# A graph layer over 128 small graphs: VectorE copies u into the third chunk's PSUM buffer, in place of four matmuls of TensorE

## The chip, the cores and the metric

The kernel runs on one core of one Trainium2 chip. The metric is the device time of one execution in microseconds (us). All times of the trace come from one profiled execution.

## What is computed

There are B = 128 graphs with N = 128 nodes each; x is (128, 128, 64), adj is (128, 128, 128), and the hidden width H is 192. The reference, cut to what matters:

```python
mask = (adj > 0.0)
W1a, W1b = W1[:F], W1[F:]
xj_proj = x @ W1a
diff = x[:, :, None, :] - x[:, None, :, :]
h = relu(xj_proj[:, :, None, :] + diff @ W1b + b1)
hm = einsum('bjkh,bjk->bjh', h, mask)
deg = sum(mask, axis=-1)
y = hm @ W2 + deg[..., None] * b2
out = layernorm(x + y)
```

The bracket splits into u_j + v_k, with u = x (W1a + W1b) + b1 and v = -x W1b. So for each node j the kernel needs the sum of relu(u_j + v_k) over its neighbours k only. About a quarter of the entries of adj are positive, so a node has some 30 neighbours.

## The kernel before, in words

Work goes in batches of G = 4 graphs, 32 of them; the first two and the last two are unrolled, and a loop of 14 passes runs two batches at a time (`for_batches`). Below, the first to fourth graph of a batch are those with gi = 0 to 3.

**Chunks.** The neighbours of a node are numbered (slots), and a chunk holds CS = 4 slots of every node. A graph has C = 9 chunks. VectorE makes one-hot matrices `pick` (bf16, slots by `tensor_scalar is_equal` on `slot`, line 638); TensorE multiplies them by v, kept as two f16 parts in `uv`, which gathers v_k of each slot into a PSUM buffer of 128 x 4 x 192 f32 (`add_v`, line 889, eight matmuls a chunk). There are three such buffers, D0 to D2, and chunk c uses D[c % 3].

**How u gets into a buffer.** Three ways exist. For the chunks of SET = (0, 1, 4, 6, 8) ScalarE writes u, broadcast over the four slots, into the buffer ahead of the matmuls (`set_u`, line 397). For those of KEPT = (3, 5) the buffer keeps what the chunk three before left there, and the pick matrix is the difference of the two (`less_kept`, line 645). For chunk 2, and for chunk LANES = 7 with a matrix of its own (`lane`), TensorE adds u by four matmuls of 128 x 384 (`add_u`, line 880).

**What leaves a buffer.** Chunks 1, 3, 5, 7 go through ScalarE's relu into SBUF (`take_relu`, line 404), and GpSimd adds them up (lines 331 to 354). Chunks 0, 2, 4, 6, 8 go through VectorE, which takes the relu and adds to `run` in one operation (`sum_chunk`, `add_relu`, line 655). The surplus of unfilled slots is taken off in the sum of chunk 0 by `empty` (ScalarE, line 427).

**Beside the chunks** TensorE, in program order: `transpose_x` of the next graph behind chunk 1, `project_back` of the graph two before behind chunk 2 (lines 873 to 875), `project` of the next graph behind chunk 3 (line 849), `take_high` behind chunk 5 (line 854), and `transpose_sum` of the graph before behind chunk 8 (lines 863, 865). ScalarE: `copy_x_t`, `high_part` (uv, u), `low_part`, `copy_h_t`, `deviation` and `normalise`. VectorE, for the next batch: the mask, counts and slots in the first and second graph, lanes in the second and third, picks at the places of PICK_AT; `pick_lanes` (line 631) in the first graph, and `number_lane_slots` (line 627) at the end of the fourth.

**Order.** Every engine's order is written out by hand, and all waits are semaphores: D_ready (chunk done), sum_done and relu_done (buffer read), u_set (u written), picked (pick matrices), low_done and u_done (uv and u ready). At the end of each graph VectorE and TensorE load a number and branch (`beyond`): more than 9 chunks' worth of neighbours would be handled there (`spill`), which these data do not need.

```python
                elif c - 3 in BY_ACT:
                    pe.wait_ge(relu_done, NA * b + BY_ACT.index(c - 3) + 1)
                else:
                    wait(pe, sum_done, ND * b)
                if c == LANES:
                    add_u(d, q, lane[p][:, gi])
                elif c not in SET + KEPT:
                    add_u(d, q, ident_b[:])
```

## Time and profile before

| | us |
|---|---|
| median of 3 runs (lowest, highest) | 1636.19 (1635.21, 1636.81) |
| the profiled execution, device time | 1638.32 |
| its span in the trace | 1636.6 |
| TensorE busy, matmuls / weight loads | 1463.2 / 1228.8 |
| ScalarE busy | 1306.1 |
| VectorE busy | 1226.9 |
| GpSimd busy | 1220.8 |
| granted TensorE clock, mean | 0.99 of full |

The busy time of the matmuls counts each to its modelled end, so that pipelined ones overlap; the pitch from one group of matmuls to the next is the better price. DMA moves 19.7 MB in all and is busy for some 5% of the span.

### The profile page before, as it was taken

The numbers are of one execution on the slowest core, as the hardware profiler recorded it, in microseconds if no ns is written. First come the engines' busy times: TensorE is split into PE (matmuls) and PEld (weight loads), VectorE is DVE, ScalarE is ACT, GpSimd is POOL, SyncE is SP. The second block draws the span as 40 slices with busy tenths as digits, with TensorE's granted clock in tenths as the row PEclk, the third lists the DMA queues.
The fourth block names the chain that finished last, engine by engine and source line by source line (L and its number), as shares of the span: only waits on it lengthen the run. The fifth ranks groups of instructions, "written<-read, shape, count | busy, mean of one in ns | idle before, by whom it ended". The sixth has DMA issues, their size and how long they took to land.

```text
span 1636.6 us, 44599 instructions
## 1 busy us (share of the span) xinstructions
PE 1463.2 (89%) x13674; PEld 1228.8 (75%) x13767; DVE 1226.9 (75%) x2067; ACT 1306.1 (80%) x2529; POOL 1220.8 (75%) x1233
## 2 busy tenths in 40 slices
PE   5998989989898998989989899898989989899897
PEld 3777777777777787777777777777777777777776
DVE  6787767777786877777877777787867777778673
ACT  3888878878787887878878888787887878788686
POOL 2777867777787787777868778786876778678676
PEclk9999999999999999999999999999999999999898
DMA  1000000000000000000000000000000000000000
GB/s 30 7 14 12 14 14 13 8 10 14 14 14 15 7 11 14 14 14 7 14 10 14 14 14 7 11 14 14 14 11 11 10 14 14 14 7 11 7 5 6
DMA packets 52795, 19.74 MB, mean 12 GB/s; under 512 B 36099, under 2 KB 52612, under 8 KB 52612
## 3 DMA queue, kind: packets, MB, share of 16 engines
q1 hardware_dynamic: 52612, 16.94, 4.1%
q8 instruction: 159, 2.61, 0.7%
q14 instruction: 24, 0.20, 0.0%
HBM read 12.73 MB, written 4.19 MB: 10 GB/s over the span
## 4 chain that ended last, share of the span: by engine, by line
PE 50%; ACT 30%; issue 16%; DVE 2%; ACTq 1%; POOL 1%; SPq 0%; DMA 0%; POOLq 0%; DVEq 0%
PE D L889 26%; ACT relu L404 14%; PE D L880 7%; ACT D L397 5%; ACT uv L420 3%; PE pv L873 3%; PE pv L874 3%; ACT uv L415 3%; PE pa L865 3%; PE pv L875 2%; ACT empty L427 2%; PE pa L849 1%; ACT scrap L437 1%; PE pa L863 1%; ACT lane_t L381 1%
## 5 line engine op out<-in xcount | busy, mean ns | idle before, releaser
L889 PE MATMUL D<-uv,pick 128*128 128x192 f16 x9216 | 932.1, 247 | 80.0 <-ACT D L397 42.9
L889 PEld LDWEIGHTS D<-uv,pick 128*128 128x128 bf16 x9216 | 775.7, 99 | 200.9 <-issue 81.7
L655 DVE SCALAR_TENSOR_TENSOR run<-D,run 128x768 f32<-128x768 f32 x512 | 487.8, 953 | 199.8 <-PE D L889 199.7
L404 ACT ACTIVATE relu<-D 128x768 f32<-128x768 f32 x512 | 413.1, 807 | 259.4 <-PE D L889 259.2
L397 ACT ACTIVATE D<-u 128x768 f32<-128x768 f32 x640 | 519.6, 812 | 36.0 <-DVE run L655 13.7
L331 POOL TENSOR_TENSOR total<-relu 128x384 f32<-128x384 f32 x256 | 269.0, 1071 | 247.7 <-ACT relu L404 246.3
L337 POOL TENSOR_TENSOR total<-total,relu 128x384 f32<-128x384 f32 x256 | 284.6, 1132 | 46.4 <-ACT relu L404 43.7
L638 DVE TENSOR_SCALAR pick<-slot 128x2048 bf16<-128x2048 bf16 x256 | 234.6, 918 | 0.0
L655 DVE SCALAR_TENSOR_TENSOR run<-D,empty 128x768 f32<-128x768 f32 x128 | 122.6, 958 | 92.1 <-PE D L889 33.9
L352 POOL TENSOR_TENSOR half<-half,run 128x384 f32<-128x384 f32 x128 | 183.8, 1436 | 10.0
L344 POOL TENSOR_TENSOR half_l<-relu 128x384 f32<-128x384 f32 x128 | 127.8, 998 | 66.9 <-ACT relu L404 66.9
L339 POOL TENSOR_TENSOR half<-total 128x384 f32<-128x384 f32 x128 | 149.3, 1166 | 10.0
L865 PE MATMUL pa<-lane_t,half_l 128*96 128x128 f32 x1024 | 147.6, 274 | 0.0
L350 POOL TENSOR_TENSOR half<-half,run 128x384 f32<-128x384 f32 x128 | 127.7, 998 | 3.8 <-issue 3.6
L865 PEld LDWEIGHTS pa<-lane_t,half_l 128*96 128x96 f32 x1024 | 126.6, 164 | 0.9
L849 PE MATMUL pa<-w_uv,x_t 65*128 65x384 f32 x256 | 108.8, 507 | 0.8 <-ACT x_t L409 0.8
L880 PE MATMUL D<-uv,ident_b 128*128 128x384 f16 x512 | 106.8, 332 | 0.0
L880 PE MATMUL D<-uv,lane 128*128 128x384 f16 x512 | 105.1, 328 | 1.5 <-DVE run L655 1.5
L645 DVE TENSOR_TENSOR pick<-pick 128x2048 bf16<-128x2048 bf16 x64 | 93.3, 1457 | 0.0
L676 DVE RECIPROCAL rstd<-std 128x1 f32<-128x1 f32 x128 | 20.7, 162 | 92.8 <-ACT std L440 92.8
L354 POOL TENSOR_TENSOR acc<-half 128x192 f32<-128x192 f32 x128 | 76.2, 595 | 10.0
L863 PE MATMUL pa<-ident,acc 128*97 128x128 f32 x256 | 70.5, 275 | 4.2 <-POOL acc L354 2.5
(135 smaller groups left out, 1667.2 us busy)
## 6 DMA issues: line engine op xcount, KB each, us to landing
adj_in<-in_adj_dram SPq DMA_DIRECT2D x32, 256.0 KB, 2.9
x_in<-in_x_dram SPq DMA_DIRECT2D x32, 128.0 KB, 2.2
out_dram<-y SPq DMA_DIRECT2D x128, 32.0 KB, 1.4
w1a<-in_L_gnn_W_dram SPq DMA_DIRECT2D x1, 48.0 KB
w1b<-in_L_gnn_W_dram SPq DMA_DIRECT2D x1, 48.0 KB
w_top<-in_L_gnn_W_dram SPq DMA_DIRECT2D x1, 24.0 KB
w_low<-in_L_gnn_W_dram SPq DMA_DIRECT2D x1, 24.0 KB
w_uv<-in_L_gnn_b_dram SPq DMA_DIRECT2D x1, 0.8 KB
```

What stands on the lines that cost most here:

```text
L331: nc.gpsimd.tensor_tensor(total[:, part], relu[:, 0, part], relu[:, 1, part], ALU.add).then_inc(added, 1)
L337: nc.gpsimd.tensor_tensor(total[:, part], total[:, part], relu[:, 2, part], ALU.add).then_inc(added, 1)
L339: nc.gpsimd.tensor_tensor(half[:], total[:, 0:2], total[:, 2:4], ALU.add).then_inc(added, 1)
L344: nc.gpsimd.tensor_tensor(half_l[q][:], relu[:, 3, 0:2], relu[:, 3, 2:4], ALU.add).then_inc(added, 1)
L352: nc.gpsimd.tensor_tensor(half[:], half[:], run[q][:, 2:4], ALU.add).then_inc(added, 1)
L397: nc.scalar.activation(D[buffer(c)][:, :, 0:H], u[q][:].unsqueeze(1).to_broadcast([P, CS, H]), ACT.Copy).then_inc(u_set, 1)
L404: nc.scalar.activation(relu[:, k], D[buffer(c)][:, :, 0:H], ACT.Relu).then_inc(relu_done, 1)
L638: nc.vector.tensor_scalar(pick[p][:, CS * c:CS * c + CS], slot[p][:], float(CS * GROUP[c] + 1), None, ALU.is_equal).then_inc(picked, 1)
L655: return nc.vector.scalar_tensor_tensor(out=run[q][:], in0=D[buffer(c)][:, :, 0:H], scalar=0.0, in1=with_, op0=ALU.max, op1=op)
L865: last = pe.matmul(pa[0:HH, t * N:(t + 1) * N], half_l[q][:, s, t * HH:(t + 1) * HH], back, start=False, stop=s == 1, skip_group_check=True)
L880: pe.matmul(d[:, PER_BANK * k:PER_BANK * (k + 1), 0:H], whose, uv[q][:, t, 0:H].unsqueeze(1).to_broadcast([P, PER_BANK, H]), start=t == 0, ...
L889: last = pe.matmul(d[:, PER_BANK * k + s, 0:H], one_hot, uv[q][:, t, H:2 * H], start=False, stop=not alone and s == PER_BANK - 1 and t == ...
```

## The change

Chunk 2 (PUT) joins the chunks whose buffer holds u ahead of the matmuls, and VectorE writes it, behind its sum of chunk 8 of the graph before and behind the branch. The buffer was last read by that very sum. Beside that: ScalarE's `empty_slots` moves from ahead of `deviation` to behind `copy_h_t`; VectorE's `number_lane_slots` moves behind the branch and the copy; TensorE waits for pick matrices in the first graph of a batch only; ScalarE's write of u waits for the copy that last read that buffer; o_acc starts at 1, so that waits on it are always on a positive value; the first turn of the spill loops is no longer unrolled; a third buffer is opened by zero matmuls at the start. The diff, cut:

```diff
+    PUT = 2
...
+        u_put = sem("u_put")
...
-                pool.wait_ge(o_acc, OC * (b + 1))
+                pool.wait_ge(o_acc, OC * (b + 1) + 1)
...
                 nc.scalar.activation(uv[q][:, 0, 0:2 * H], pa[:, 0:2 * H], ACT.Copy).then_inc(high_done, 1)
+                wait(act, u_put, b - 1)
                 nc.scalar.activation(u[q][:], pa[:, 0:H], ACT.Copy).then_inc(u_done, 1)
...
-                    if more:
-                        empty_slots(b + 1, 1 - q, p_next, gi_next, n if gi_next else n + 1)
                     if known_above(b, 1):
                         deviation(b - 2, q)
                     if more:
...
                         set_u(b + 1, 1 - q, 1)
                     if after:
                         copy_h_t(b - 1)
+                    if more:
+                        empty_slots(b + 1, 1 - q, p_next, gi_next, n if gi_next else n + 1)
                     if known_above(b, 1):
                         normalise(b - 2, q)
...
+            def put_u(b, q):
+
+                dve.wait_ge(u_done, b + 1)
+                wait(dve, sum_done, ND * b)
+                dve.wait_ge(o_acc, OC * b + 1)
+                nc.vector.tensor_copy(D[buffer(PUT)][:, :, 0:H],
+                                      u[q][:].unsqueeze(1).to_broadcast([P, CS, H])).then_inc(u_put, 1)
+
...
-            for step in PICK_ORDER[:7]:
+            for step in PICK_ORDER[:3]:
+                pick_next(0, 0, step)
+            put_u(0, 0)
+            for step in PICK_ORDER[3:7]:
                 pick_next(0, 0, step)
...
-                        if later and (gi, c) == (3, 8):
-                            number_lane_slots(n + 1)
...
                     beyond(b, q, p, gi)
+                    if among(1, b, B):
+                        put_u(b + 1, 1 - q)
+                    if later and gi == 3:
+                        number_lane_slots(n + 1)
...
                 d = D[buffer(c)]
-                if c == LANES:
+                if gi == 0 and c == LANES:
                     pe.wait_ge(lanes_picked, n + 1)
-                else:
+                elif gi == 0:
                     pe.wait_ge(picked, PICKS * n + picks_for(c))
...
+                elif c == PUT:
+                    pe.wait_ge(u_put, b + 1)
                 elif c - 3 in BY_DVE:
...
-                else:
-                    wait(pe, sum_done, ND * b)
                 if c == LANES:
                     add_u(d, q, lane[p][:, gi])
-                elif c not in SET + KEPT:
-                    add_u(d, q, ident_b[:])
-                return add_v(d, q, p, gi, CS * c, c in SET + KEPT)
+                return add_v(d, q, p, gi, CS * c, c != LANES)
...
-            for c in range(2):
+            for c in range(3):
```

How the change moves instructions, at three places. The first is TensorE in the loop, chunk 2 of a graph. Before:

```order
L845 MATMUL pa<-ident,x_in0 65x128 [waits x_in_s0,low_done,h_t_done]
L880 MATMUL D2<-uv0,ident_b 128x2x192 [waits sum_done,picked]
L880 MATMUL D2<-uv0,ident_b 128x2x192 x3
L889 MATMUL D2<-uv0,pick0 128x192 x8
L873 MATMUL pv<-centre,x_t0 128x64 [waits z_done,h_t_done,lane_done]
```

Now:

```order
L861 MATMUL pa<-ident,x_in0 65x128 [waits x_in_s0,low_done,h_t_done]
L905 MATMUL D2<-uv0,pick0 128x192 [waits u_put]
L905 MATMUL D2<-uv0,pick0 128x192 x7
L889 MATMUL pv<-centre,x_t0 128x64 [waits z_done,h_t_done,lane_done]
```

The four matmuls that brought u into D2 are gone, and the first of the eight others waits for u_put.

The second is ScalarE at the end of the third graph, from its write of `uv`'s low part to `y`. Before:

```order
L420 ACTIVATE uv1<-pa 128x384 [waits rest_ready]
L381 ACTIVATE lane_t1<-pv 128x512 [waits h_t_ready,lane_t_ready]
L18 ISA [waits placed,u_done]
L427 ACTIVATE empty<-u1,fewer0 128x192 [waits sum_done]
L437 ACTIVATE scrap,sq_sum<-z0 128x64 [waits z_done]
L440 ACTIVATE std<-sq_sum,eps 128x1 [waits rstd_done,sq_done]
L18 REGISTER_ALU [waits u_done]
L397 ACTIVATE D0<-u1 128x4x192 [waits sum_done]
...
L397 ACTIVATE D1<-u1 128x4x192 [waits relu_done]
L432 ACTIVATE h_t<-pa 97x256 [waits y_ready,h_t_ready]
L18 REGISTER_ALU [waits rstd_done]
L445 ACTIVATE y<-z0,rstd 128x64 [waits out_s0]
```

Now:

```order
L423 ACTIVATE uv1<-pa 128x384 [waits rest_ready]
L383 ACTIVATE lane_t1<-pv 128x512 [waits h_t_ready,lane_t_ready]
L440 ACTIVATE scrap,sq_sum<-z0 128x64 [waits z_done]
L443 ACTIVATE std<-sq_sum,eps 128x1 [waits rstd_done,sq_done]
L18 ISA [waits u_done]
L399 ACTIVATE D0<-u1 128x4x192 [waits sum_done]
...
L399 ACTIVATE D1<-u1 128x4x192 [waits relu_done]
L435 ACTIVATE h_t<-pa 97x256 [waits y_ready,h_t_ready]
L18 REGISTER_ALU [waits placed,u_done]
L430 ACTIVATE empty<-u1,fewer0 128x192 [waits sum_done]
L18 REGISTER_ALU [waits rstd_done]
L448 ACTIVATE y<-z0,rstd 128x64 [waits out_s0]
```

`empty` stood ahead of both writes of u into D0 and D1 and stands behind them now.

The third is VectorE around the end of the fourth graph and the loop's back edge, from the last sum to the sum of chunk 0 of the next graph. Before:

```order
L655 SCALAR_TENSOR_TENSOR run<-D,run 128x768 [waits sum_done]
L627 TENSOR_TENSOR slot_l<-pv,mask_l 128x512 [waits mask_l_done,rank_l_ready]
L691 TENSOR_LOAD lanes_i
L691 ISA x2
L692 COMPARE_AND_BRANCH
...
L220 COMPARE_AND_BRANCH
L655 SCALAR_TENSOR_TENSOR run<-D,empty 128x768 [waits added,empty_done,D_ready]
L631 TENSOR_TENSOR pick<-slot_l,slot_ones 128x2048 [waits slot_l_done]
```

Now:

```order
L667 SCALAR_TENSOR_TENSOR run<-D,run 128x768 [waits sum_done]
L703 TENSOR_LOAD lanes_i
L703 ISA x2
L704 COMPARE_AND_BRANCH
...
L591 COPY D<-u 128x4x192 [waits o_acc]
L639 TENSOR_TENSOR slot_l<-pv,mask_l 128x512 [waits mask_l_done,rank_l_ready]
...
L222 COMPARE_AND_BRANCH
L667 SCALAR_TENSOR_TENSOR run<-D,empty 128x768 [waits added,empty_done,D_ready]
L643 TENSOR_TENSOR pick<-slot_l,slot_ones 128x2048 [waits slot_l_done]
```

The copy stands behind the branch, `slot_l` behind the copy, and the next graph's first sum behind both.

## Rows read from the trace of the kernel before

**Rows 1.** The page: the span, busy time of each engine, and the chain by engine.
```profile
span 1636.6 us, 44599 instructions
PE 1463.2 (89%) x13674; PEld 1228.8 (75%) x13767; DVE 1226.9 (75%) x2067; ACT 1306.1 (80%) x2529; POOL 1220.8 (75%) x1233
PE 50%; ACT 30%; issue 16%; DVE 2%; ACTq 1%; POOL 1%; SPq 0%; DMA 0%; POOLq 0%; DVEq 0%
```

**Rows 2.** The chain of waits, 841 to 878 us: start, duration, what.
```profile
841.26 1.49 PE D L889 x16
...
853.86 0.83 PE D L889 x8
854.70 0.11 PE pa L845
854.81 0.65 PE D L880 x4
...
857.07 0.68 PE D L889 x8
857.76 0.82 ACT relu L404
...
862.54 0.34 ACT empty L427
...
864.91 0.82 ACT D L397
865.78 0.83 PE D L889 x8
...
877.29 1.32 PE D L889 x16
```

**Rows 3.** Timeline, ScalarE and TensorE, third graph: start, duration, operation [idle before].
```profile
852.99 0.81 ACT L397 ACTIVATE D<-u 128x768 f32<-128x768 f32 x1
...
853.74 0.37 ACT L432 ACTIVATE h_t<-pa 97x256 f32<-97x256 f32 x1
...
854.01 0.34 ACT L445 ACTIVATE y<-z,rstd 128x64 f32<-128x64 f32 x1
...
854.73 0.81 ACT L404 ACTIVATE relu<-D 128x768 f32<-128x768 f32 x1 [0.39 <-PE D L889]
...
856.33 0.35 ACT L409 ACTIVATE x_t<-pa,scale 65x128 f32<-65x128 f32 x1
...
857.57 0.84 PE L849 MATMUL pa<-w_uv,x_t 65*128 65x384 f32 x2
857.76 0.81 ACT L404 ACTIVATE relu<-D 128x768 f32<-128x768 f32 x1 [1.09 <-PE D L889]
```

**Rows 4.** Timeline, fourth into first graph: VectorE, and one add of GpSimd.
```profile
876.37 0.94 DVE L655 SCALAR_TENSOR_TENSOR run<-D,run 128x768 f32<-128x768 f32 x1
877.23 0.68 DVE L627 TENSOR_TENSOR slot_l<-pv,mask_l 128x512 bf16<-128x512 f32 x1
878.18 0.96 DVE L655 SCALAR_TENSOR_TENSOR run<-D,empty 128x768 f32<-128x768 f32 x1 [0.28 <-PE D L889]
879.05 3.15 POOL L352 TENSOR_TENSOR half<-half,run 128x384 f32<-128x384 f32 x1
879.06 2.28 DVE L631 TENSOR_TENSOR pick<-slot_l,slot_ones 128x2048 bf16<-128x2048 bf16 x1
883.08 1.48 DVE L638 TENSOR_SCALAR pick<-slot 128x2048 bf16<-128x2048 bf16 x1
888.80 0.94 DVE L655 SCALAR_TENSOR_TENSOR run<-D,run 128x768 f32<-128x768 f32 x1
```

**Rows 5.** Timeline, end of the first graph: ScalarE's set_u, TensorE's chunks 0 and 1.
```profile
887.82 0.81 ACT L397 ACTIVATE D<-u 128x768 f32<-128x768 f32 x1 [0.50 <-DVE run L655]
889.61 1.49 PE L889 MATMUL D<-uv,pick 128*128 128x192 f16 x16
```

**Rows 6.** Timeline at three back edges, VectorE and TensorE.
```profile
131.30 0.96 DVE L655 SCALAR_TENSOR_TENSOR run<-D,empty 128x768 f32<-128x768 f32 x1 [2.30 <-POOL half L352]
828.72 1.49 PE L889 MATMUL D<-uv,pick 128*128 128x192 f16 x16 [2.48 <-issue]
...
928.10 1.49 PE L889 MATMUL D<-uv,pick 128*128 128x192 f16 x16 [2.46 <-issue]
```

**Rows 7.** Groups by line and shape: busy us, mean ns | idle before.
```profile
L655 DVE SCALAR_TENSOR_TENSOR run<-D,run 128x768 f32<-128x768 f32 x512 | 487.8, 953 | 199.8 <-PE D L889 199.7
L621 DVE TENSOR_SCALAR lane<-pv,node 128x512 bf16<-128x512 f32 x32 | 23.8, 743 | 3.3 <-PE pv L808 3.3
L566 DVE TENSOR_SCALAR mask<-adj_in 128x512 bf16<-128x512 f32 x32 | 15.7, 491 | 0.0
```

**Rows 8.** Timeline, end of the second graph: GpSimd's add, VectorE's pick and sums.
```profile
850.89 0.99 POOL L337 TENSOR_TENSOR total<-total,relu 128x384 f32<-128x384 f32 x1
851.64 0.79 DVE L638 TENSOR_SCALAR pick<-slot 128x2048 bf16<-128x2048 bf16 x1
852.36 0.94 DVE L655 SCALAR_TENSOR_TENSOR run<-D,run 128x768 f32<-128x768 f32 x1
853.49 0.96 DVE L655 SCALAR_TENSOR_TENSOR run<-D,empty 128x768 f32<-128x768 f32 x1 [0.19 <-POOL half L339]
```

**Rows 9.** The picks of line 638 (half of them): shortest, median, longest, ns.
```profile
L638 DVE TENSOR_SCALAR pick<-slot x256: 672/748/1523, 21.4 to 1584.2; 128x2048 bf16<-128x2048 bf16 x128
```

More of the change, by code:

```diff
@@ L510, in _ @@
         def _(dve):
+            nc.vector.sem_inc(o_acc, 1)
             dve.wait_ge(pool_const, CONSTS)
@@ L686, in spill @@
                 dve.wait_ge(o_D, OC * b + o + 1)
-                wait(dve, o_acc, OC * b + o)
+                dve.wait_ge(o_acc, OC * b + o + 1)
                 add_relu(C - 1, q, run[q][:]).then_inc(o_acc, 1)
@@ L695, in beyond @@
                                             -float(BASE), None, ALU.add).then_inc(o_step, 1)
-                    spill(b, q, p, gi, 0)
-                    with dve.Fori(1, OC) as o:
+                    with dve.Fori(0, OC) as o:
                         spill(b, q, p, gi, o)
@@ L908, in chunk @@
                     pe.wait_ge(relu_done, NA * b + BY_ACT.index(c - 3) + 1)
-                else:
-                    wait(pe, sum_done, ND * b)
                 if c == LANES:
                     add_u(d, q, lane[p][:, gi])
-                elif c not in SET + KEPT:
-                    add_u(d, q, ident_b[:])
-                return add_v(d, q, p, gi, CS * c, c in SET + KEPT)
+                return add_v(d, q, p, gi, CS * c, c != LANES)
             def spill(b, q, p, gi, o):
+                pe.wait_ge(sum_done, ND * (b + 1))
                 pe.wait_ge(o_pick, OC * b + o + 1)
-                wait(pe, o_acc, OC * b + o)
+                pe.wait_ge(o_acc, OC * b + o + 1)
                 add_u(D[buffer(C - 1)], q, ident_b[:])
@@ L925, in beyond @@
                 with nc.tensor.If(lanes > P):
-                    pe.wait_ge(sum_done, ND * (b + 1))
-                    spill(b, q, p, gi, 0)
-                    with pe.Fori(1, OC) as o:
+                    with pe.Fori(0, OC) as o:
                         spill(b, q, p, gi, o)
-                    pe.wait_ge(o_acc, OC * (b + 1))
+                    pe.wait_ge(o_acc, OC * (b + 1) + 1)
                 with nc.tensor.Else():
```

## The prediction

> **What bounds the kernel now.** I read the page first for the weight of each engine, then the chain of waits, then the timeline, to see which wait ends last at each place of a graph. The page gives TensorE 1463.2 us of 1636.6, ScalarE 1306.1, VectorE 1226.9 and GpSimd 1220.8, and the chain is half TensorE and nearly a third ScalarE [rows 1]. No engine is full, so the bound is a loop between engines. I call c1 the moment at which TensorE starts chunk 1 of a graph; where a row holds 16 matmuls from chunk 0 on, c1 is 0.66 behind its start. In the third graph of a batch (gi = 2) c1 is at 853.86 and that of the fourth at 865.78: 11.92 us. The chain [rows 2] shows the two halves of it. From c1 to ScalarE's relu of chunk 3 at 857.76 it is TensorE: 3.90 us, with the four add_u matmuls of chunk 2 (0.65) in it. From there to the next c1 it is ScalarE: 8.02 us without a gap, and `empty` (0.34) is a step of it. ScalarE had been idle for 1.09 us before that relu [rows 3], so it really waited for TensorE.
>
> Not every graph is bound so. The second graph (841.92 to 853.86, 11.94) is like the third [rows 2]. In the fourth TensorE itself is full after the relu (take_high, chunks 6 to 8, count_lane_slots, transposes), and `empty` is not on the path; the next c1 comes at 877.95, 12.17 later. In the first graph VectorE has pick_lanes (2.28), a pick of 1.48, the mask and the counts. From its sum of chunk 0 at 878.18 to that of chunk 8 at 888.80 it never rests [rows 4], and ScalarE sat idle 0.50 for its sum of chunk 6 before it could set u for chunk 0; TensorE gets c1 at 890.27, 12.09 after that first sum [rows 5]. At the loop's back edge TensorE idles 2.48 us with `issue` as its reason, once in two batches [rows 6].
>
> **What changes, part by part.** (1) *Four matmuls of 128x384 go*: 0.65 us of the chain per graph [rows 2]. (2) *ScalarE's `empty` goes behind set_u of chunk 1 and copy_h_t*: 0.34 off the 8.02. Behind set_u of chunk 1 ScalarE idles 0.39 before the next relu [rows 3]. h_t starts 0.75 behind set_u, y 0.27 later for 0.34 [rows 3]; with `empty` between them y ends 1.70 behind set_u, and the relu starts 1.74 behind it today, so the move costs nothing there. Were it later, x_t would be: it ends 2.82 after c1, and `project`, at 3.71 today and 3.06 then, leaves it 0.24 to spare. (3) *VectorE gets one copy of 128x768 f32 from SBUF into PSUM per graph.* No row writes PSUM from VectorE. Above, the nearest row is its sum of the same 768 elements from PSUM, 953 ns, started every 0.88 when back to back; below, the mask from f32 SBUF takes 491 ns for 512 elements, against 743 for 512 out of PSUM, so a fast form would be some 0.55 for 768 [rows 7]. The slow end is 743 / 512 x 768 = 1.11. I take 0.95 (0.88 of VectorE's time), since a PSUM operand made the 512 elements slow; 0.55 and 1.11 go into the range. The Trainium skill, VectorE: DVE Perf Modes, "The perf-mode tier table", says that with fp32 any PSUM operand holds the copy at one element a cycle; its cycle table would make this an estimated 0.93 us, and the sum the same within 3 us. (4) *The waits on `picked` leave TensorE's queue in three graphs of four*; they lie behind queued matmuls and had long been met: nothing. (5) *`number_lane_slots` goes behind the branch and the copy*, and chunk 0 of the fresh graph on VectorE waits behind both. project_back, which wants it, comes 1.4 us after c1: covered. (6) The wait of ScalarE's `u` on u_put is met eight chunks earlier. SP, its DMAs and GpSimd move nowhere; two more zero matmuls run once.
>
> **Second and third graph.** Does the copy come in time? Ahead of the third graph's c1 VectorE starts the last sum of the graph before 1.50 earlier (852.36), the next one 1.13 later, 0.19 of it the branch [rows 8], so the copy runs from 0.37 before c1 to 0.58 after; chunk 2 now wants it at 0.77. Then both parts count: 0.65 + 0.34 = 0.99. Sums of chunks 0, 2, 4 and 6 come up to 0.9 later than now and still before chunks 3, 5, 7 and set_u need them (0.2 spare at the least). But the pick ahead of the last sum meets GpSimd. Today GpSimd's add ends at 851.88 and the pick, started at 851.64, ends at 852.43, 0.55 behind it [rows 8]. GpSimd's adds hang on relu 5, whose distance to c1 shrinks by 0.34, so the pick ends 0.34 later and the copy is at chunk 2 about 0.2 late. Worth: 0.99 + 0.99 - 0.2 = 1.78 per batch.
>
> **Fourth and first graph, together.** c1 of the fourth to c1 of the second is 24.49 today (865.78 to 890.27) [rows 2, 5]. The last sum of the fourth starts as chunk 8 lands, 10.59 after c1 (876.37) [rows 4], and will at 9.94, 0.65 sooner. Then VectorE: sum 0.88, branch 0.19, copy 0.88, slot_l 0.69, so the first graph's sum of chunk 0 starts at 12.58 (12.40 now). The 12.09 from there stay, as they are VectorE's. Sum 24.67: 0.16 lost. TensorE's 0.65 twice is saved and waits it out: what is late next is set_u of chunk 0, behind the sum of chunk 6. At a back edge TensorE's stall covers the copy: 0.65 gained if VectorE's own restart is short, 0.35 if it is as long as the 2.1 us that the first edge allows (2.30 idle less the branch) [rows 6]; I take 0.45.
>
> **Sum.** A pass of the loop (two batches, 99.4 us from 828.72 to 928.10 [rows 6]): 2 x 1.78 - 0.16 + 0.45 = 3.85, times 14 = 54. Batches outside it: three with successors 3 x 1.6 = 4.8, the last, where VectorE prepares nothing, 4 x 0.99 = 4; start: +0.9 copy, -0.65. Together 62 us. The profiled execution took 1638.3 (span 1636.6, 1.7 around it), 2.1 above the median of 1636.2. 1638.3 - 62 = 1576, against the median **1574 us**, 3.8% less.
>
> **Rivals.**
> *B, VectorE is no bound* (0.16): all four graphs gain as their TensorE and ScalarE rows allow, 0.65 + 0.99 + 0.99 + 0.65 = 3.28 per batch, 105 us: 1531. For it: picks span 672 to 1523 ns [rows 9], and if the shifted first graph frees its pick of 1.48 it gains 0.8. Against: the unbroken VectorE row from 878.18.
> *C, VectorE late by collisions* (0.19): the copy itself works, but every graph's last pick runs into a GpSimd add (up to 1.0 us) and chunk 2 waits 0.3 to 0.7: 128 x 0.3 = 38 us given back, 1612; range 1598 to 1632. For it: pick_lanes and GpSimd's add of 3.15 us on the same stretch [rows 4]. The Trainium skill, SBUF — State Buffer, "Who interferes with whom", says that of a GpSimd operation and a VectorE one that uses both ports the one that starts first keeps them to its end and the other is blocked. By that the trace agrees: the pick ends 0.55 behind the add and the shortest pick takes 0.67 [rows 8, 9].
> *D, slower* (0.07): VectorE's write into PSUM is slow. The place is chunk 2's wait. Every graph's copy lies on the path once its slack of 0.2 is gone, four per batch, so it decides from a copy of 0.95 + 0.2 + 1.93/4 = 1.6 us on (1.93 is half of a pass's 3.85). At 1.8 it takes 4 x 0.65 = 2.6 per batch, 0.67 more than is gained: 21 us over 32 batches, 1657. For it: nothing shows that write. Against it: 743 ns for 512 elements, 1.45 ns each, is the slowest such row out of PSUM [rows 7], and 1.6 us would be 2.1 each.
> *E, the copy runs in the fast form* (0.08): 0.4 less on VectorE's path per batch plus the 0.2: 19 us more, 1555.
> That the change doesn't do what it says has little room: the four matmuls are gone from the order of instructions. My forecast, A, has 0.50.
>
> **Range and chances.** A with its bounds (copy 0.55 to 1.11, edge, collisions, one pick of 0.8 us more or less per batch, 26 us) is 1548 to 1602. Taking in part of B and C gives 1542 to 1612, with some 0.2 outside. A measurement here tells 0.2% (3 us) from no change. Faster by more: 0.50 + 0.16 + 0.08 + 0.16 of C = 0.90; within: 0.03; slower: 0.07.
>
> **What would show it.** Right: DVE gets a group D<-u x128 of 0.9 to 0.96 us; add_u with ident_b is gone; c1 to c1 is near 10.95 in the second and third graph, c1 of fourth to c1 of second near 24.6; ScalarE's longest wait stays TensorE's chunk 3 but shrinks to 0.45; set_u of chunk 0 in the first graph waits for VectorE longer than 0.5. Wrong: chunk 2 waiting for D<-u by more than 0.3 in many graphs (C, D); the first graph shortened too (B); a copy near 0.55 (E).

## The result, and the profile after

The changed kernel takes **1611.0 us** (median of 4 runs, 1607.2 to 1613.7), the kernel before 1635.9 beside it: a ratio of 0.984 (95% interval 0.982 to 0.986), 25 us less where 62 were forecast. The profiled execution took 1607.2 us, 1605.4 of it span. The page, answering to [rows 1]:

```profile
span 1605.4 us, 43554 instructions
PE 1406.1 (88%) x13257; PEld 1170.7 (73%) x13257; DVE 1339.3 (83%) x2195; ACT 1310.7 (82%) x2529; POOL 1214.7 (76%) x1233
PE 28%; ACT 25%; issue 24%; DVE 17%; POOL 3%; DVEq 1%; ACTq 1%; SPq 0%; POOLq 0%; DMA 0%
```

TensorE has 57 us less work and VectorE 112 more, as planned, but VectorE's share of the chain went from 2% to 17%. The groups by line and shape, answering to [rows 7]:

```profile
L591 DVE COPY D<-u 128x768 f32<-128x768 f32 x128 | 123.0, 961 | 46.1 <-DVEq L713 37.9 <-DVE run L667 0.5
L667 DVE SCALAR_TENSOR_TENSOR run<-D,run 128x768 f32<-128x768 f32 x512 | 486.3, 950 | 113.1 <-PE D L905 112.5
```

The copy costs what was forecast (961 ns; 0.95). What TensorE waited for, by line: us in total, times, longest.

```profile
PE D L905 <- issue: 21.3, 13, 3.1
PE pv L889 <- DVE lane L633: 21.2, 31, 0.7
PE pv L889 <- DVE slot L597: 18.7, 30, 0.7
...
PE D L905 <- DVE D L591: 6.8, 24, 0.8
```

Chunk 2 (line 905) waits little for the copy. The waits of project_back (line 889) are new: once per batch it waits 0.68 for `lane` and once 0.62 for `slot`. Before, this was all it had:

```profile
PE pv L873 <- DVE slot L585: 1.3, 1, 1.3
```

VectorE, end of the first graph and start of the second:

```profile
828.17 0.94 DVE L667 SCALAR_TENSOR_TENSOR run<-D,run 128x768 f32<-128x768 f32 x1
829.67 0.96 DVE L591 COPY D<-u 128x768 f32<-128x768 f32 x1 [0.56 <-DVEq L713]
830.54 0.95 DVE L667 SCALAR_TENSOR_TENSOR run<-D,empty 128x768 f32<-128x768 f32 x1
831.41 0.68 DVE L597 TENSOR_TENSOR slot<-pv,mask_t 128x512 bf16<-128x512 f32 x1
```

and TensorE there, then in the third graph:

```profile
830.69 0.83 PE L905 MATMUL D<-uv,pick 128*128 128x192 f16 x8
832.14 0.43 PE L889 MATMUL pv<-centre,x_t 64*128 64x64 f32 x2 [0.62 <-DVE slot L597]
...
844.00 0.43 PE L889 MATMUL pv<-centre,x_t 64*128 64x64 f32 x2 [0.68 <-DVE lane L633]
```

pv is one buffer: `slot` and `lane` read what TensorE wrote there, and project_back overwrites it, so it waits for them (slot_done, lane_done). On VectorE they stand behind the sum of chunk 0, and that now stands behind the copy. ScalarE in the third graph, answering to [rows 3]:

```profile
841.70 0.44 ACT L430 ACTIVATE empty<-u,fewer 128x192 f32<-128x192 f32 x1
842.05 0.34 ACT L448 ACTIVATE y<-z,rstd 128x64 f32<-128x64 f32 x1
842.43 0.81 ACT L406 ACTIVATE relu<-D 128x768 f32<-128x768 f32 x1
843.27 0.81 ACT L399 ACTIVATE D<-u 128x768 f32<-128x768 f32 x1
844.02 0.35 ACT L411 ACTIVATE x_t<-pa,scale 65x128 f32<-65x128 f32 x1
845.72 0.81 ACT L406 ACTIVATE relu<-D 128x768 f32<-128x768 f32 x1 [1.35 <-PE D L905]
```

`empty` fits into ScalarE's gap as forecast, but the wait for chunk 3 is 1.35, not 0.45 (1.09 before). Last, TensorE at two of the loop's back edges, answering to [rows 6]:

```profile
816.48 1.49 PE L905 MATMUL D<-uv,pick 128*128 128x192 f16 x16 [1.51 <-issue]
...
914.41 1.49 PE L905 MATMUL D<-uv,pick 128*128 128x192 f16 x16 [1.52 <-issue]
```

The stall of 2.48 is 1.5 now.

The yardstick below is the time from TensorE's transpose_x of one graph to that of the next, which stands right behind c1; each number is the mean over the batches 4 to 27 of one profiled execution, worked out from the starts of line 845 (861 in the changed kernel). "Edge" is the fourth graph whose end is the loop's back edge, "behind" the first graph behind it; the last column is one pass (two batches). The rows e1 to e19 are the experiments below. A row is one execution, not a median: the changed kernel's and e10's were the fastest of their runs, e4's and e15's the slowest, by 4 to 9 us or 0.3 to 0.6 a pass.

```
                          edge behind second third fourth first |  pass
before                   14.67  12.89  11.94 11.91  12.01 12.49 |  99.77
after                    13.30  12.50  11.93 11.82  11.36 13.50 |  98.16
e1  slots ahead of sum   13.09  12.56  11.25 11.07  11.35 13.56 |  95.20
e4  no copy, no add_u    14.15  13.04  11.59 11.67  11.35 12.98 |  98.06
e10 e1 and e4 together   13.12  12.54  10.95 10.92  11.36 12.99 |  93.75
e2  before, empty moved  14.70  12.56  11.62 11.68  12.00 13.15 |  99.01
e3  after, empty back    13.30  12.78  12.28 11.84  11.36 13.73 |  99.40
e6  before and the copy  15.41  12.79  12.28 11.91  12.01 13.70 | 102.29
e11 copy ahead of branch 15.14  12.80  11.05 11.55  11.36 14.01 |  98.52
e13 e1, earlier picks    13.92  12.20  11.15 11.08  11.36 13.53 |  95.45
e7  before, rolled       12.47  13.28  11.94 11.91  12.01 12.48 |  97.94
e15 after, unrolled      14.69  13.37  11.93 11.82  11.35 13.48 | 100.39
e14 e1, unrolled         14.69  13.09  11.24 11.07  11.36 13.53 |  97.29
e16 unrolled on TensorE  14.64  13.20  11.92 11.83  11.36 13.48 | 100.19
e17 unrolled on VectorE  13.43  12.48  11.94 11.82  11.36 13.49 |  98.29
e18 TensorE, three turns 14.48  13.14  11.93 11.82  11.35 13.48 |  99.97
e12 before, fewer waits  15.30  13.01  11.94 11.91  12.01 12.49 | 100.51
e19 e1 and the waits     14.59  12.96  11.22 11.15  11.97 13.60 |  97.85
```

Read "before" against "after": the second and third graph gained next to nothing, the fourth its 0.65, the first lost 1.01, and 1.37 came back at the edge and 0.39 behind it.

TensorE's clock has a part in the first two columns. In these traces it falls to half (1.2 GHz) inside the loop only around a back edge or at the loop's entry, in some passes and not in others. Here are the 13 back edges of each profiled execution, edge and behind added up: how many pairs ran at full clock (2.4 GHz), their mean, and the same for the pairs with a stretch at half clock.

```
                          full mean | half mean
before                      10 27.23 |  3  28.47
after                       12 25.58 |  1  27.91
e1  slots ahead of sum      13 25.62 |  0
e10 e1 and e4 together      13 25.67 |  0
e6  before and the copy      2 26.94 | 11  28.52
e11 copy ahead of branch     2 27.02 | 11  28.22
e7  before, rolled          13 25.76 |  0
e15 after, unrolled          7 26.96 |  6  29.50
e16 unrolled on TensorE      7 26.95 |  6  29.14
e17 unrolled on VectorE     11 25.53 |  2  29.26
e18 TensorE, three turns     9 26.87 |  4  29.22
e12 before, fewer waits      7 27.48 |  6  29.31
e19 e1 and the waits        10 26.87 |  3  30.34
```

### The profile page after: what moved, and what is told of

The parts are those of the page before. It is cut to its first block, busy times and chain, and to the rows that moved or that the text cites. A ratio compares the mean times of both kernels' runs of the same rounds, so it can differ in the third digit from the quotient of the medians.

```text
span 1605.4 us, 43554 instructions
## 1 busy us (share of the span) xinstructions
PE 1406.1 (88%) x13257; PEld 1170.7 (73%) x13257; DVE 1339.3 (83%) x2195; ACT 1310.7 (82%) x2529; POOL 1214.7 (76%) x1233
## 3 DMA queue, kind: packets, MB, share of 16 engines
q8 instruction: 142, 2.33, 0.6%
## 4 chain that ended last, share of the span: by engine, by line
PE 28%; ACT 25%; issue 24%; DVE 17%; POOL 3%; DVEq 1%; ACTq 1%; SPq 0%; POOLq 0%; DMA 0%
PE D L905 15%; ACT relu L406 12%; DVE run L667 7%; ACT D L399 3%; PE pv L889 3%; PE pv L890 2%; ACT uv L423 2%; ACT uv L417 2%; PE pv L891 2%; PE pa L865 1%; DVE lane L633 1%; DVE mask L570 1%; POOL total L339 1%; DVE slot L597 1%; DVE above L579 1%
## 5 line engine op out<-in xcount | busy, mean ns | idle before, releaser
L333 POOL TENSOR_TENSOR total<-relu 128x384 f32<-128x384 f32 x256 | 272.8, 1086 | 224.0 <-ACT relu L406 223.7
L650 DVE TENSOR_SCALAR pick<-slot 128x2048 bf16<-128x2048 bf16 x256 | 218.4, 854 | 0.0
L341 POOL TENSOR_TENSOR half<-total 128x384 f32<-128x384 f32 x128 | 162.2, 1267 | 10.0
L591 DVE COPY D<-u 128x768 f32<-128x768 f32 x128 | 123.0, 961 | 46.1 <-DVEq L713 37.9
L354 POOL TENSOR_TENSOR half<-half,run 128x384 f32<-128x384 f32 x128 | 142.3, 1112 | 10.0
L352 POOL TENSOR_TENSOR half<-half,run 128x384 f32<-128x384 f32 x128 | 127.9, 999 | 0.7 <-DVE run L667 0.6
L657 DVE TENSOR_TENSOR pick<-pick 128x2048 bf16<-128x2048 bf16 x64 | 104.8, 1638 | 0.0
L356 POOL TENSOR_TENSOR acc<-half 128x192 f32<-128x192 f32 x128 | 92.8, 725 | 10.0
L889 PE MATMUL pv<-centre,x_t 64*128 64x64 f32 x256 | 55.5, 297 | 40.9 <-DVE lane L633 21.2
L889 PEld LDWEIGHTS pv<-centre,x_t 64*128 64x128 f32 x256 | 37.9, 185 | 65.5 <-DVE lane L633 28.3
```

Source lines behind the costliest of these rows:

```text
L333: nc.gpsimd.tensor_tensor(total[:, part], relu[:, 0, part], relu[:, 1, part], ALU.add).then_inc(added, 1)
L341: nc.gpsimd.tensor_tensor(half[:], total[:, 0:2], total[:, 2:4], ALU.add).then_inc(added, 1)
L352: nc.gpsimd.tensor_tensor(half[:], half[:], run[q][:, 0:2], ALU.add).then_inc(added, 1)
L354: nc.gpsimd.tensor_tensor(half[:], half[:], run[q][:, 2:4], ALU.add).then_inc(added, 1)
L650: nc.vector.tensor_scalar(pick[p][:, CS * c:CS * c + CS], slot[p][:], float(CS * GROUP[c] + 1), None, ALU.is_equal).then_inc(picked, 1)
L889: pe.matmul(pv[:, 0:O], x_t[gi][0:F], centre[:], start=True, stop=False)
```

## The experiments

Theory T: the copy makes number_slots and assign_lanes late, and project_back waits for them. All ratios are to the kernel before measured beside it, with 95% intervals. Differences in us are between medians; the kernel before itself came out between 1634.7 and 1639.6 from one group of runs to the next, so they are good to a few us.

**Slots ahead of the sum (e1).** In VectorE's loop body:

```diff
                     for c in range(C):
+                        if later and (gi, c) == (1, 0):
+                            number_slots(n + 1, 1 - p)
+                        if later and (gi, c) == (2, 0):
+                            assign_lanes(n + 1, 1 - p)
                         if c in BY_DVE:
                             sum_chunk(b, q, c)
```

(and the same four lines gone from behind the sum.)

> The changed kernel with two VectorE operations moved: number_slots (second graph) and assign_lanes (third graph) stand ahead of the sum of chunk 0 instead of behind it; nothing else. Theory T (project_back of TensorE waits for these two, and the copy pushed them back): TensorE's waits of 0.62 and 0.68 us ahead of project_back go, second and third interval fall from 11.9 and 11.8 to about 11.2 each, some 1.3 us per batch, 40 us in all: 1571. Rival R (VectorE has no time left wherever its work stands): 1611, the wait moves to chunk 3 or to set_u. Rival G (GpSimd collisions decide): anywhere from 1600 to 1625 and no clear change of the two intervals.

**1565.4 us, 0.956 (0.954 to 0.957).** T holds: in the third graph `lane` starts right behind the copy,

```profile
820.11 0.96 DVE L591 COPY D<-u 128x768 f32<-128x768 f32 x1
820.98 0.74 DVE L633 TENSOR_SCALAR lane<-pv,node 128x512 bf16<-128x512 f32 x1
821.64 0.95 DVE L667 SCALAR_TENSOR_TENSOR run<-D,empty 128x768 f32<-128x768 f32 x1
```

and the second and third graph lose 0.68 and 0.75, the two waits. Nothing else moved by more than 0.21. This is the best of all kernels here that compute everything, 46 us below the changed one.

**No copy (e4), and no copy with slots first (e10).** put_u and its waits are taken out, and nothing takes their place: u is missing from chunk 2 in the result of both. Chunk 2 waits for the sum of the graph before.

```diff
-                    if among(1, b, B):
-                        put_u(b + 1, 1 - q)
...
                 elif c == PUT:
-                    pe.wait_ge(u_put, b + 1)
+                    wait(pe, sum_done, ND * b)
```

> The changed kernel without VectorE's copy: chunk 2 starts on the sum of chunk 8 of the graph before and finds no u in its buffer, so u is left out of the result of chunk 2. It keeps the absence of the four matmuls. Theory T: without the copy VectorE's slots and lanes come early, all four intervals take the gain of TensorE and ScalarE: 3.3 us per batch, 1530 to 1545. Rival M (the four matmuls were hidden anyway): about 1611. Rival R gives the same as T here, 1530 to 1545.

> No VectorE copy (u is left out of chunk 2, as in e4_no_copy) and number_slots and assign_lanes ahead of the sum of chunk 0, as in e1_slots_first. e4 without a copy came out at 1603, slower than e1 with one, and VectorE waited 97 us for empty there. Theory T': in e4 the sum of chunk 0 waits for the moved empty and holds slots and lanes back; with these two ahead of it the wait of project_back goes: second and third interval from 11.62 and 11.67 to 10.9 to 11.1, 32 x 1.3 = 40 us: 1562, and the first graph stays at 13.0. If something else than their place behind the sum slowed e4: 1603.

e4: **1602.7 us, 0.978 (0.976 to 0.980)**; e10: **1550.7 us, 0.947 (0.943 to 0.951)**. e4 missed: I took the copy for the cause, but without it VectorE's sum of chunk 0 is held by `empty` instead, and `slot` and `lane` behind it are late all the same. e4, what VectorE and TensorE waited for:

```profile
DVE run L666 <- ACT empty L429: 97.2, 95, 1.6
```
```profile
PE pv L885 <- DVE lane L632: 23.4, 31, 2.6
...
PE pv L885 <- DVE slot L596: 17.1, 30, 0.7
```

With `slot` and `lane` ahead of it (e10) the second and third graph take 10.95 and 10.92, the 0.99 less that the prediction had for them. The copy's own price is e1 against e10: 15 us between the medians, and 1.45 a pass in the profiled executions, which is 20 in 14 passes. The clock separates the two: e10's runs go from 1541.7 us at a granted clock of 0.996 to 1558.0 at 0.987, those of e1 lie at 0.993 to 0.997.

**`empty` alone, both ways (e2, e3).** e2 is the kernel before with ScalarE's move only, e3 the changed kernel without it:

```diff
                     if after:
                         copy_h_t(b - 1)
+                    if more:
+                        empty_slots(b + 1, 1 - q, p_next, gi_next, n if gi_next else n + 1)
```

> The kernel before with the move of ScalarE's empty_slots alone; add_u of chunk 2 stays on TensorE and VectorE makes no copy. By the prediction's term (0.34 us in the second and third graph of a batch): 22 us less, 1614, with these two intervals at 11.6. If the place of empty is not on the path: 1636. If it is the whole gain of the change: 1611.

> The changed kernel with ScalarE's empty_slots back in its old place. Theory T (TensorE's project_back waits for VectorE's slots and lanes, which stand behind the sum of chunk 0): ScalarE's 0.34 us stood in the shadow of that wait, and the sum of chunk 0 no longer waits for empty, so the second and third interval stay within 0.2 of 11.9 and 11.8, whole time 1600 to 1618. Rival of the prediction (the 0.34 counted in full in second and third graph): 22 us slower than the change, 1633.

e2: **1623.9 us, 0.991 (0.990 to 0.993)**; e3: **1627.8 us, 0.993 (0.991 to 0.995)**, a miss for T. The move gains 12 us alone (14 by the ratio) and 17 beside the copy (1627.8 against the changed kernel's 1611.0). In e2 VectorE's sum of chunk 0 now waits for `empty`, 112 times in all,

```profile
DVE run L655 <- ACT empty L427: 103.1, 112, 1.6
```

and still the second and third graph get 0.32 and 0.23 shorter. The first graph between edges takes 0.66 more, but not by that wait: its sum of chunk 0 starts 0.26 ahead of the graph's transpose_x, against 0.27 in the kernel before. It is pick_lanes behind it that takes 2.98 in place of 2.28, on average over these twelve graphs. In [rows 4] it and GpSimd's add start together, and the add takes 3.15. In e2 the add starts first and takes 1.00, pick_lanes takes longer, and GpSimd's next operation, 0.59 in the kernel before, takes longer in its turn. Of the 32 pick_lanes of e2 the 14 that start with no GpSimd operation under way take 2.28 each, the 18 others 2.83 to 3.09:

```profile
871.30 1.00 POOL L352 TENSOR_TENSOR half<-half,run 128x384 f32<-128x384 f32 x1
871.49 2.97 DVE L631 TENSOR_TENSOR pick<-slot_l,slot_ones 128x2048 bf16<-128x2048 bf16 x1
872.38 2.52 POOL L354 TENSOR_TENSOR acc<-half 128x192 f32<-128x192 f32 x1
```

**The copy alone (e6).** The kernel before with put_u and its wait, while TensorE still adds u over it:

```diff
                 else:
-                    wait(pe, sum_done, ND * b)
+                    pe.wait_ge(u_put, b + 1)
```

> The kernel before with VectorE's copy added in the place it has in the change, and chunk 2 waiting for it, but TensorE still adds u by four matmuls that overwrite the copy; empty_slots where it was. The price of the copy alone. Theory T: chunk 2's own 0.65 us of add_u leaves slots and lanes nearly on time, so second and third graph lose 0.1 to 0.3 each; fourth and first lose 0.6 to 1.0 together except at a back edge: some 1 us per batch, 1655 to 1670. Rival R (VectorE full, every copy on the path): up to 128 x 0.95 = 121 us more, 1757. Hidden anyway: 1636.

**1675.3 us, 1.024 (1.022 to 1.025)**: 39 us, more than expected. The copy takes 1.21 of the first graph between edges, 0.34 of the second and 0.74 of the edge, and nothing of the third and fourth. What it takes at the edge goes with the clock: at full clock edge and behind take 26.94 (27.23 before), but 11 of 13 pairs have a stretch at half clock, where 3 had before.

**The copy ahead of the branch (e11).** VectorE's branch seemed to cost it 0.56 ahead of the copy, so e1 with the copy ahead of it and without its wait on o_acc (right only as long as no graph takes the branch):

```diff
+                    if among(1, b, B):
+                        put_u(b + 1, 1 - q)
                     beyond(b, q, p, gi)
-                    if among(1, b, B):
-                        put_u(b + 1, 1 - q)
```

> e1_slots_first with VectorE's copy ahead of the branch instead of behind it (and without its wait on o_acc); the result is right only as long as no graph takes the branch, and these data have none. In the change the copy at the end of the first and fourth graph starts 0.56 to 0.64 us behind the end of the sum, in the others 0.14. Theory (the branch costs VectorE about 0.6 us where its queue holds nothing ahead of it): the copy follows the sum at once, and the branch hides under it: 0.5 us per batch on the fourth-to-first chain of VectorE, 16 to 30 us: 1537 to 1550. If the copy only moves the branch's cost to the next sum: 1565.

**1613.2 us, 0.985 (0.981 to 0.989)**: 48 us slower than e1, against the expectation. Two things got worse. In the Else branch VectorE's sequencer raises o_acc, for which GpSimd waits before it adds `run`; behind the copy that comes later. GpSimd's waits in e11 (a line that e1 does not have):

```profile
POOL half L352 <- DVEq L712: 59.4, 104, 1.1
```

And TensorE stalls longer at the edges, though its own code is the same, e11 and then e1:

```profile
PE D L904 <- issue: 36.7, 14, 3.0
```
```profile
PE D L905 <- issue: 20.0, 13, 1.9
```

The edge column takes 2.05 more, the third and the first graph 0.48 and 0.45; 11 of 13 pairs at the edge have a stretch at half clock, in e1 none. How much of the 48 us is GpSimd's wait was not tested apart. A branch's increments are work for somebody, and their place in the order may have a price.

**Picks earlier (e13).** What holds the first graph at 13.5? e1 with two picks moved ahead:

```diff
-(3, 1), (3, 3), (3, 7), (4, 3))
+(3, 1), (3, 3), (3, 5), (3, 7))
```

> e1_slots_first with VectorE's last two picks one place earlier: chunk 6's behind chunk 5 of the fourth graph and chunk 8's behind chunk 7 of it, where VectorE idles for TensorE, instead of chunk 8's in the first graph of the next batch. Theory T': in e1 the first graph (13.55 between edges, 12.6 behind one) is bound by VectorE's row of work from its sum of chunk 0 on, so 0.68 to 1.5 us less work there gives 0.6 to 0.9 us per batch, 20 to 28 us: 1540, and the fourth stays at 11.36. If the first graph is bound by something else: 1565.

**1567.2 us, 0.958 (0.956 to 0.960)**: no gain, the first graph between edges stays at 13.53. The pick of 1.48 is gone from it, but pick_lanes took 2.83 there in place of 2.28. What sets this graph stays open.

**The spill loops (e7, e15, e14).** The change also rolls up the first turn of the never-taken spill loops, to which the prediction gave no term. e7 is the kernel before with that alone (and the o_acc offset that it needs), e15 and e14 are the changed kernel and e1 without it. The lines on TensorE, cut (its wait for sum_done also moves into `spill`), as e7 has them; VectorE's are alike:

```diff
                 with nc.tensor.If(lanes > P):
-                    spill(b, q, p, gi, 0)
-                    with pe.Fori(1, OC) as o:
+                    with pe.Fori(0, OC) as o:
                         spill(b, q, p, gi, o)
```

> The kernel before with the spill loops of TensorE and VectorE rolled from their first turn (and o_acc started at 1), nothing else: shorter code that these data never run. If the length of the code sets what a loop's back edge costs, the fourth interval at the 14 edges falls from 14.65 by about 1 us, all others stay at 12.50, 11.94, 11.91, 12.01: 1622. If the edge of the change is shorter for another reason: 1636.

> The changed kernel with the first turn of the spill loops unrolled again on TensorE and VectorE, as before the change; code these data never run. e7 showed the rolled loops alone at 0.984 of the kernel before. Theory S (the gain of the change is the shorter code at the loop's back edge, and the move of u brings nothing net): 1630 to 1640, within 0.4% of the kernel before. Rival U (the move of u brings part of the gain by itself): 1611 to 1622, as the two would then not add up.

> e1_slots_first with the same unrolled spill code. If order and code length add up, 1565 + 25 = 1590, with second and third interval still at 11.2 and 11.1. If the edge's cost is hidden behind VectorE's chain once the order is mended: 1565 to 1572.

e7: **1614.0 us, 0.984 (0.981 to 0.987)**; e15: **1635.7 us, 1.000 (0.999 to 1.001)** over 10 runs; e14: **1597.4 us, 0.977 (0.976 to 0.979)**. So the rolled loop is worth 22 us alone (27 by the ratios), 25 in the changed kernel and 32 in e1 (36 by the ratios), and the move of u, of `empty` and of the waits together is worth nothing. It shows in the edge columns only. In e7 no stall for `issue` at TensorE's chunks is longer than 0.3:

```profile
PE D L889 <- issue: 6.3, 27, 0.3
```

**Which engine, and how much code (e16, e17, e18).** The changed kernel with one turn unrolled on TensorE alone, on VectorE alone, and with three on TensorE:

```diff
-                    with pe.Fori(0, OC) as o:
+                    spill(b, q, p, gi, 0)
+                    spill(b, q, p, gi, 1)
+                    spill(b, q, p, gi, 2)
+                    with pe.Fori(3, OC) as o:
```

> The changed kernel with the first turn of the spill loop unrolled again on TensorE alone (twelve more matmuls in each never-taken branch, 56 more rows of TensorE). Theory L (the 25 us that the rolled spill turn gives are the length of TensorE's own code at the back edge): 1632 to 1637, fourth graph at the edge near 14.7 from c1 to c1, as with both unrolled (1635.66). Rival V (it is VectorE's code, or both must be short): 1607 to 1615, fourth graph at the edge 13.3.

> The changed kernel with the first turn of the spill loop unrolled again on VectorE alone. Theory L (TensorE's code length): no more than 3 us above the changed kernel's 1611, edge 13.3. Rival V (VectorE's code length): 1630 to 1637, edge near 14.7.

> The changed kernel with three turns of TensorE's spill loop unrolled (168 more rows on TensorE in place of 56), VectorE's loop rolled. Theory L with a cost in proportion to the code that the edge has to bring in: another 2 times 25 us above one turn, 1680 to 1690, all at the 14 edges (3.5 us more each). Rival J (a fixed cost once a branch's body is longer than what can be stepped over, not growing with length): 1632 to 1640, as with one turn. Were TensorE's code not the matter at all: 1611.

e16: **1636.7 us, 1.000 (0.998 to 1.002)**; e17: **1613.7 us, 0.986 (0.984 to 0.988)**; e18: **1633.3 us, 0.998 (0.996 to 0.999)**. It is TensorE's code. One turn is four matmuls of add_u and eight of add_v, so that e16 has 96 matmuls more in the loop's eight branches and e18 288; the 56 and 168 rows of the expectations are not single instructions. The price does not grow with the length: e18 brings in more code (the instruction queue's packets and MB, e16 and then e18, 142 and 2.33 after),

```profile
q8 instruction: 158, 2.59, 0.7%
```
```profile
q8 instruction: 175, 2.87, 0.7%
```

and stalls the same, e16 and then e18:

```profile
PE D L905 <- issue: 40.9, 14, 3.1
```
```profile
PE D L905 <- issue: 39.3, 14, 3.1
```

What one stall brings with it, in e16: TensorE idles 3.06, and behind it eight matmuls of a chunk take 1.49 in place of 0.82. From 432 to 435 us the granted clock is 0.50 of full, from 441 to 444 it is 1.00 again.

```profile
429.34 1.78 PE L905 MATMUL D<-uv,pick 128*128 128x192 f16 x16 [3.06 <-issue]
...
434.06 1.49 PE L905 MATMUL D<-uv,pick 128*128 128x192 f16 x8
...
449.07 0.82 PE L905 MATMUL D<-uv,pick 128*128 128x192 f16 x8
```

So the 25 us have two parts. At full clock the turn costs 1.37 at an edge (26.95 against 25.58), 18 us in 13 edges; the rest goes with the clock. The runs agree: the twelve of e16 go from 1631.2 us at a granted clock of 0.990 to 1647.6 at 0.976, and the changed kernel's at 0.991 took 1613.7, 17.5 less than the first. Why the clock falls at some edges and not at others was not tested.

**The waits on `picked` (e12, e19).** e12 is the kernel before with them in the first graph only, as in the change; e19 is e1 with them in all four. The edit of e19 (that of e12 goes the other way):

```diff
-                if gi == 0 and c == LANES:
+                if c == LANES:
                     pe.wait_ge(lanes_picked, n + 1)
-                elif gi == 0:
+                else:
                     pe.wait_ge(picked, PICKS * n + picks_for(c))
```

> The kernel before with TensorE waiting for the pick matrices in the first graph of a batch only. The prediction priced these waits at nothing: 1636, all intervals as before. If the fewer instructions shorten the back edge as e7 did: some 5 to 10 us less, all of it at the edges.

> The kernel with slots ahead of the sums (1565.4), with TensorE's waits for pick matrices put back into all four graphs of a batch. In the kernel before, taking them out cost 9 us at the edges (1645.2). Theory W (each of those waits, or the place of the code that they shift, helps at the edge here too): 1554 to 1560. Rival N (what the edge costs depends on the whole layout of the code, so that the sign of such an edit does not carry over): 1565 or more.

e12: **1645.2 us, 1.006 (1.004 to 1.007)**, 9 us lost by taking waits out. e19: **1601.2 us, 0.977 (0.975 to 0.979)**, 36 us lost by putting them in. The first is outside what was expected; the second falls to rival N, by more than I had thought of. The signs are opposite. Most of each lies at the edges; in e19 another 0.62 lies in each fourth graph between edges. At full clock edge and behind take 0.25 more in e12 and 1.25 more in e19; in e12 the larger part is the clock, with 6 pairs of 13 at half clock where the kernel before had 3. A wait that is always met is therefore not free here, and what it costs does not carry from one layout of the code to another.

## Why the prediction was wrong

**Second and third graph, the failed step: "Sums of chunks 0, 2, 4 and 6 come up to 0.9 later than now and still before chunks 3, 5, 7 and set_u need them".** I followed the delayed sums to their readers and not what is queued behind them on VectorE. `slot` and `lane` come behind the sum of chunk 0, and project_back waits for them on TensorE, between chunk 2 and chunk 3. Forecast 1.78 a batch; measured 0.10 (11.94 + 11.91 less 11.93 + 11.82). Against the kernel before, e1 with the copy has 1.53 and e10 without it 1.98. Part (5) of the prediction did ask this question, for `slot_l` and the first graph alone.

**`empty`: "so the move costs nothing there".** True of ScalarE, whose gap held it. But VectorE's sum of chunk 0 wants it, and without the copy that wait alone keeps `slot` and `lane` late (e4). In the first graph the move shifted GpSimd's add ahead of pick_lanes and cost 0.66 (e2). The sum had no term for that; rival C named this pair for a different place, chunk 2.

**Fourth and first graph.** The fourth gained the 0.65; the first lost 1.01 where the sum had room for 0.81, so the pair takes 24.86 (24.67 forecast, 24.50 before). One part was mis-sized: between sum and copy VectorE idles 0.56 to 0.68 behind its branch at the ends of first and fourth graph (65 times, line 713), where I had taken 0.19 from [rows 8], the end of a second graph. That row puts the 0.19 down to GpSimd's `half`, not to the branch. Without the copy the first graph stands at 12.99 already (e10), and pick_lanes takes 2.76 there on average, which is 0.48 of the 0.50 above the kernel before. With the copy it is 2.28 again (e1), so the copy's own part is, as an estimate, 0.57 and these 0.48 together. Taking a pick out of the graph did not shorten it (e13). The rest is open.

**The edge and the spill loops.** The sum had 0.45 a pass at the edge for the copy's cover. e15, with the spill loops as before, has a loss of 0.50 there in its trace (28.06 for edge and behind, 27.56 before); at full clock it is a gain of 0.27 (26.96 against 27.23), and the loss is six pairs at half clock where there were three. And "(4) ... nothing" for the waits was wrong in kind (e12, e19). The rolled loop, in the diff and without a term, brings 25 us (1635.7 to 1611.0): all that the measurement shows. (The 2.23 a pass between the two rows of the table is too much, as these were the slowest and the fastest of their runs.) The forecast's sign was right for a reason that was not in it. That 1611 lies inside the widest range, at C's end of it, is luck: that end was there for collisions.

**Two small slips.** 24.67 less 24.49 is 0.18, and the sum uses 0.16. And 0.55 for a fast copy does not follow from 491 ns for 512 elements, which makes 0.74 for 768; nothing hangs on it.

**What held.** The copy took 961 ns, where the sum had 0.95. The Trainium skill, VectorE: DVE Perf Modes, "The perf-mode tier table", has a float32 copy with an operand in PSUM run at one element a cycle, from which 0.93 was estimated, and the trace agrees. Rival D, a slow write into PSUM, and rival E, a fast form, are both out. Rival C named about the right time (1612) by the wrong mechanism: chunk 2 waited 6.8 us in all for the copy, not 38. Nor did its row show much of a collision: the pick of [rows 8] took 0.79, and the median of [rows 9] is 0.748. The 10.95 for the second and third graph is reached only without the copy (10.95 and 10.92 in e10); with it, and the waits for `slot` and `lane` gone, they take 11.25 and 11.07 (e1).

**Left open.** By what rule TensorE's code sets the stall at the edge, and what brings the clock down behind it. Shown is that twelve more matmuls in each never-taken branch cost 25 us, that twenty-four more on top cost nothing, that waits alone move the time by 9 and 36 us, and that the stall also grew where only VectorE's order changed (e11).

## What to carry to other kernels

When an operation is put into an engine's queue, list everything queued behind it up to the point where the engine has slack, and for each item its waiters, shared buffers included: the two operations that decided here were neither in the diff nor near it in the code. Then move the short operations that others wait for ahead of the long one; that edit (e1) was worth more than the change. And give every line of a diff a term, code that never runs too: at a loop's back edge it can weigh as much as the whole rest. Before two kernels are compared, put their granted clocks side by side: a part of the difference can be the clock.

## What the runs showed of the hardware

- **Never-taken code on TensorE costs time at a loop's back edge**: twelve matmuls more in each of the loop's eight branches made TensorE's stalls for `issue` 40.9 us in 14 times (e16) where they were 21.3 in 13 (after), and the kernel 25 us longer; the same on VectorE costs 2.7 us at most (e17 against after, two medians whose runs overlap).
- **The clock falls behind some of these stalls**: in 6 of 13 pairs of graphs around an edge in e16, after an idle of 3.06 us in the one shown; a chunk's eight matmuls then took 1.49 where they take 0.82. With the first turn rolled up it was 1 of 13 (after) and none of 13 (e1, e7, e10).
- **VectorE's branch has two prices**: the copy behind it started 0.56 to 0.68 late in 65 graphs and followed with 0.14 between sum and copy in others (840.39 + 0.94 to 841.47 in the trace after):

```profile
840.39 0.94 DVE L667 SCALAR_TENSOR_TENSOR run<-D,run 128x768 f32<-128x768 f32 x1
841.47 0.96 DVE L591 COPY D<-u 128x768 f32<-128x768 f32 x1
```

- **The same VectorE row takes longer or shorter by what GpSimd does beside it**: pick_lanes took 2.28 in [rows 4], starting with GpSimd's add, which took 3.15, and 2.97 in e2, starting 0.19 behind an add of 1.00. Of its 32 rows in e2 the 14 with no GpSimd operation under way at their start took 2.28, the 18 others 2.83 to 3.09. The mask from f32 SBUF took 706 ns on average, against 491 in [rows 7]:

```profile
L570 DVE TENSOR_SCALAR mask<-adj_in 128x512 bf16<-128x512 f32 x32 | 22.6, 706 | 0.0
```

  The Trainium skill, SBUF — State Buffer, "Who interferes with whom", has a VectorE operation that uses both ports blocked by a GpSimd one that began first; the mask's longer row would agree, but no run took the two apart.
